# Conditioned linear layer and routed adapter FFN on one core: loads re-queued, weight pieces recut, an adapter split moved, sigmoid routing, GpSimd's work reordered

### Which function is being tuned?

```python
# first layer: one adapter slot for each of the 8 sequences
A, Bm = lora_As[itok], lora_Bs[itok]                  # (8,512,16), (8,16,512)
y = x @ W.T + b + ((x @ A) @ Bm) * 2.0
# second layer: 8 experts of rank 16, the two best are mixed
logits = y @ W_router.T                               # (1024, 8)
rw, sel = top_k(logits, 2);  rw = softmax(rw)
w = scatter of rw to the 8 experts
h = einsum('td,erd->ter', y, A_e)                     # (1024, 8, 16)
out = x + y @ W_base.T + b_base + einsum('ter,te,eor->to', h, w, B_e) * 2.0
```

### Which lines change?

The first weight block is recut: the first piece carries 128 stationary columns instead of 256, the second, on ScalarE's queue, the right part of the moving columns, and the last the other 384 stationary columns. The slot indices, the second piece and the base bias are issued on ScalarE's queue; the bias column rides with the weights. The bias sum is taken between the splits of the weight blocks. GpSimd waits for the low part of the bias sum before it splits the first half of x, puts two adapters ahead of the last block, and splits the second half after the first `split`. `stack` writes three copies of the adapter sum in one operation, and the low copy is formed after the transposition, from PSUM (`split`). The two shares of `route` come from a sigmoid of the differences, on ScalarE, in place of an exponential and three VectorE operations. The broadcast of the bias rows is issued by SyncE, the first `stack_transpose` stands ahead of `base(0, 0)`, and one warm-up matmul is added.

```diff
-IDLE = 29
+IDLE = 30
-W0_PIECES = [slice(D // 2, D + WH), slice(0, D // 2), slice(D + WH, CH)]
+CB = CH + 4
+W0_PIECES = [slice(D - P, D + WH), slice(D + WH, CB), slice(0, D - P)]
...
 # sync
-            for n, piece in enumerate(W0_PIECES):
-                sp.dma_start(wt[:, 0, piece], w[:, 0, piece]).then_inc(w0_in[n], 16)
-            sp.dma_start(idx_sb[:], idx).then_inc(idx_in, 16)
-            sp.dma_start(bcol[:], bias).then_inc(bias_in, 16)
-            for k in range(1, KB):
+            for n in (0, 2):
+                sp.dma_start(wt[:, 0, W0_PIECES[n]], w[:, 0, W0_PIECES[n]]).then_inc(w0_in[n], 16)
+            sp.dma_start(wt[:, 1, :], w[:, 1, :]).then_inc(w_in[1], 16)
+            for k in range(2, KB):
                 sp.dma_start(wt[:, k, :], w[:, k, :]).then_inc(w_in[k], 16)
-            sp.wait_ge(bsum_zero, 1)
-            sp.dma_start(bsum[0:1, 0:D], bbase).then_inc(bbase_in, 16)
...
+                if p == 0:
+                    sp.wait_ge(c_hi_done, 2)
+                    sp.wait_ge(c_lo_done, 2)
+                    for i in range(2):
+                        sp.dma_start(g_st[CROW + i:CROW + i + 1, :, :] ...).then_inc(cst_in, 16)
 # gpsimd
-            x_split(0)
+            pool.wait_ge(bsum_lo_done, 1)
+            x_split(0, range(KB - 1))
             pool.wait_ge(ab_hi_done, 2)
             pool.wait_ge(ab_lo_done, 2)
-            for b in range(NB):
-                if b == NB // 2:
-                    ...
-                    x_split(1)
...
+            put_adapter(0)
+            put_adapter(1)
+            x_split(0, (KB - 1,))
+            for b in range(2, 6):
+                put_adapter(b)
+            pool.wait_ge(ht_lo_done, 1)
+            x_split(1, range(KB))
+            put_adapter(6)
+            put_adapter(7)
 # scalar
+            act.dma_start(idx_sb[:], idx).then_inc(idx_in, 16)
+            act.dma_start(wt[:, 0, W0_PIECES[1]], w[:, 0, W0_PIECES[1]]).then_inc(w0_in[1], 16)
+            act.wait_ge(bsum_zero, 1)
+            act.dma_start(bsum[0:1, 0:D], bbase).then_inc(bbase_in, 16)
...
             hi(bs_hi[:].rearrange("p k b r -> p b k r"), ab[:, :, 1]).then_inc(ab_hi_done, 1)
-            hi(as_hl[:, :, :, 0, :], ab[:, :, 0]).then_inc(ab_hi_done, 1)
+            act.wait_ge(bsum_done, KB)
+            hi(bsum_hl[:, 0], bsum[:]).then_inc(bsum_hi_done, 1)
             for i in range(KB):
+                if i == 1:
+                    hi(as_hl[:, :, :, 0, :], ab[:, :, 0]).then_inc(ab_hi_done, 1)
...
-            def exps(p):
+            def shares(p):
                 act.wait_ge(diff_done, p + 1)
-                nc.scalar.activation(expd[:, p], diff[:, p], ACT.Exp).then_inc(exp_done, 1)
+                nc.scalar.activation(wk[:, p], diff[:, p], ACT.Sigmoid).then_inc(share_done, 1)
 # vector
+                if k == 1:
+                    dve.wait_ge(bbase_in, 16)
+                bias_sum(k - 1)
+            bias_sum(KB - 1)
             dve.wait_ge(ab_hi_done, 1)
             lo(bs_lo[:].rearrange("p k b r -> p b k r"), ab[:, :, 1], ...).then_inc(ab_lo_done, 1)
+            dve.wait_ge(bsum_hi_done, 1)
+            lo(bsum_hl[:, 1], bsum[:], bsum_hl[:, 0]).then_inc(bsum_lo_done, 1)
...
             def stack(p):
-                link(nc.vector.tensor_tensor(h_sum[:, p], t_banks(p)[:, :, TC:TA], part[:, p, :, TC:TA], ALU.add))
-                for at in (0, LROW):
-                    last = nc.vector.tensor_copy(hs[:, :, at:at + R].bitcast(F32R), h_sum[:, p])
-                nc.vector.tensor_tensor(hs[:, :, HROW:HROW + R].bitcast(F32R), h_sum[:, p],
-                                        hs[:, :, 0:R], ALU.subtract).then_inc(stack_done, 1)
+                nc.vector.tensor_tensor(
+                    copies.rearrange("p t (l c) -> p t l c", l=3)[:, :, :, 0:R],
+                    t_banks(p)[:, :, None, TC:TA].to_broadcast([P, 2, 3, R]),
+                    part[:, p, :, None, TC:TA].to_broadcast([P, 2, 3, R]), ALU.add).then_inc(stack_done, 1)
+            def split(p):
+                rows = slice(HROW, CROW)
+                dve.wait_ge(ht_done, p + 1)
+                nc.vector.scalar_tensor_tensor(
+                    out=h_t[rows, p], in0=t_banks(p)[rows, :, 2 * TA:2 * TA + P], scalar=SCALING,
+                    in1=h_t[rows, p].bitcast(F32), op0=ALU.mult, op1=ALU.subtract).then_inc(ht_lo_done, 1)
             def route(p):
...
-                link(nc.vector.tensor_scalar(den[:, p], expd[:, p], 1.0 / SCALING, 1.0 / SCALING, ...))
-                link(nc.vector.reciprocal(wk[:, p, :, 0], den[:, p]))
-                link(nc.vector.tensor_tensor(wk[:, p, :, 1], wk[:, p, :, 0], expd[:, p], ALU.mult))
...
             stack(0)
+            split(0)
             stack(1)
+            split(1)
             route(0)
...
 # tensor
             router(0)
             router(1)
+            stack_transpose(0)
             base(0, 0)
-            stack_transpose(0)
+            slots(0)
             base(0, 1)
-            slots(0)
             stack_transpose(1)
```

More of the change, by code:

```diff
@@ L57, with build @@
 PIECES = [(j, slice(0, HT)) for j in range(NB - 1)] + [(NB - 1, slice(0, HT // 2)), (NB - 1, slice(HT // 2, HT))]
-def build(nc, x, w, tbl, idx, bias, bbase, bt, out):
+def build(nc, x, w, tbl, idx, bbase, bt, out):
     with ExitStack() as ctx:
@@ L66, in sem @@
             return ctx.enter_context(nc.semaphore(name))
-        wt = sb("wt", [P, KB, CH])
+        wt = sb("wt", [P, KB, CB])
         xt = sb("xt", [P, HALVES, KB, HT])
@@ L246, in _, with x_split @@
                            allow_small_or_imprecise_dtypes=True).then_inc(const, 1)
-            def x_split(h):
-                for k in range(KB):
+            def x_split(h, ks):
+                for k in ks:
                     pool.wait_ge(x_hi_done, h * KB + k + 1)
@@ L251, in x_split, with put_adapter @@
                                             ALU.subtract).then_inc(x_lo_done, 1)
-            x_split(0)
-            pool.wait_ge(ab_hi_done, 2)
-            pool.wait_ge(ab_lo_done, 2)
-            for b in range(NB):
-                if b == NB // 2:
[L260 to L265, removed]
-                    x_split(1)
+            def put_adapter(b):
                 if b >= 2:
@@ L300, in _ @@
                    ps[:, 2 * i + 1:2 * i + 2, D - WH:WH].to_broadcast([P, 2, TC])).then_inc(m_hi_done, 1)
[L301 to L308, removed]
             act.wait_ge(g_done, 1)
@@ L314, in _, with x1_hi @@
                 hi(bsum_hl[0:1, 0, s * WH:(s + 1) * WH], ps[0:1, C_BANK + s, 0:WH]).then_inc(c_hi_done, 1)
+            def x1_hi(k):
+                hi(x_hi[:, 1, k, :], xt[:, 1, k, :]).then_inc(x_hi_done, 1)
             def take_part(p):
@@ L332, in weighted_hi @@
                    t_banks(p)[:, :, 2 * TA:2 * TA + P]).then_inc(hw_hi_done, 1)
+            act.wait_ge(x_in[1], 32)
+            x1_hi(0)
+            x1_hi(1)
             take_part(0)
+            x1_hi(2)
+            x1_hi(3)
             take_part(1)
             stack_t(0)
+            act.wait_ge(bt_in, 16)
+            nc.scalar.activation(bt_hi[:], btt[:], ACT.Copy, scale=SCALING).then_inc(bt_hi_done, 1)
             stack_t(1)
-            exps(0)
-            exps(1)
+            shares(0)
+            shares(1)
             weighted_hi(0)
@@ L345, in _ @@
             stack_t(3)
-            exps(2)
-            exps(3)
+            shares(2)
+            shares(3)
             weighted_hi(2)
@@ L364, in _ @@
             nc.vector.memset(idle[:], 0.0).then_inc(idle_zero, 1)
-            for n, c in enumerate((slice(D // 2, D), slice(0, D // 2))):
+            for n, c in ((0, slice(D - P, D)), (2, slice(0, D - P))):
                 dve.wait_ge(w0_in[n], 16)
                 nc.vector.tensor_copy(wt_hi[:, 0, c], wt[:, 0, c]).then_inc(w0_hi_done, 1)
[L368 to L384, removed]
@@ L385, in _, with bias_sum @@
-            dve.wait_ge(bias_in, 16)
-            dve.wait_ge(bbase_in, 16)
-            for k in range(KB):
+            def bias_sum(k):
                 if k > 0:
                     dve.wait_ge(bsum_done, k)
-                nc.vector.scalar_tensor_tensor(out=bsum[:], in0=wt[:, k, D:CH], scalar=bcol[:, k:k + 1],
+                nc.vector.scalar_tensor_tensor(out=bsum[:], in0=wt[:, k, D:CH], scalar=wt[:, k, CH:CH + 1],
                                                in1=bsum[:], op0=ALU.mult, op1=ALU.add).then_inc(bsum_done, 1)
+            for s in range(2):
+                dve.wait_ge(wc_hi_done, s + 1)
+                c = slice(D + s * WH, D + (s + 1) * WH)
+                lo(wt_lo[:, 0, c], wt[:, 0, c], wt_hi[:, 0, c]).then_inc(wc_lo_done, 1)
@@ new lines, in _ @@
+            dve.wait_ge(w0_hi_done, 2)
+            lo(wt_lo[:, 0, 0:D], wt[:, 0, 0:D], wt_hi[:, 0, 0:D]).then_inc(w_lo_done, 1)
+            dve.wait_ge(const, 1)
+            nc.vector.tensor_copy(ones_r[:], ones[:]).then_inc(ones_rounded, 1)
+            for k in range(1, KB):
+                dve.wait_ge(wc_hi_done, k + 2)
```

(50 more changed lines are left out.)

35 lines of the change are left out of this document (15 added, 20 removed).

### Where does the old version spend its time?

One profiled execution on the slowest core, in us unless ns is written; L12 is line 12 of the kernel. 1 busy time (PEld: TensorE's weight loads), 2 busy tenths in 40 slices (PEclk: granted clock), 3 DMA queues, 4 the chain that ended last, 5 costly groups with the idle time before them and its releaser, 6 DMA issues.

```text
span 71.3 us, 1137 instructions
## 1 busy us (share of the span) xinstructions
PE 64.2 (90%) x392; PEld 58.2 (82%) x392; DVE 45.3 (64%) x130; ACT 22.5 (32%) x53; POOL 17.9 (25%) x30
## 2 busy tenths in 40 slices
PE   4999999999979949996199999999999999999950
PEld 4989999999969749985188888999888888898940
DVE  0056299991999997389988862033589987232530
ACT  5150785059999962130030302022410010200000
POOL 6700000019999003899800000110000000000000
PEclk9999999999999999999999999999999999999999
DMA  0999999749910004565100000000120430303352
GB/s 1 266 230 383 413 284 298 267 128 278 356 57 0 0 0 109 130 146 138 48 9 5 0 0 0 0 0 0 46 101 0 193 115 0 147 0 147 147 221 74
DMA packets 4825, 8.45 MB, mean 118 GB/s; under 512 B 843, under 2 KB 2379, under 8 KB 4820
## 3 DMA queue, kind: packets, MB, share of 16 engines
q1 hardware_dynamic: 4468, 7.31, 31.5%
q10 hardware_dynamic: 288, 1.05, 4.5%
q0 software_dynamic: 64, 0.02, 0.2%
HBM read 5.26 MB, written 2.10 MB: 103 GB/s over the span
## 4 chain that ended last, share of the span: by engine, by line
PE 53%; DVE 18%; DMA 16%; ACT 5%; SPq 3%; issue 1%
PE ps L624 27%; DMA xt<-x_t 10%; PE ps L575 8%; DMA wt<-w_chunks 7%; DVE h_stack L427 6%; DVE m_lo L362 4%; PE ps L577 3%; ACT x_hi L274 3%; PE ps L633 3%; PE ps L639 3%; PE ps L641 3%; PE ps L640 3%; DVE bsum_hl L362 3%; DVE bs_lo L362 2%; DVE rt L362 2%; SPq L199 2%
## 5 line engine op out<-in xcount | busy, mean ns | idle before, releaser
L250 POOL TENSOR_TENSOR x_lo<-xt,x_hi 128x512 fp32r<-128x512 f32 x8 | 11.3, 1444 | 12.4 <-ACT x_hi L274 12.4
L624 PE MATMUL ps<-x_hi,m_lo 128*128 128x512 f32 (+1 forms) x36 | 10.1, 379 | 0.0
L575 PE MATMUL ps<-rt,x_hi 128*128 128x304 f32 x32 | 8.3, 344 | 1.1 <-DVE rt L362 1.1
L624 PE MATMUL ps<-x_hi,m_hi 128*128 128x512 f32 (+1 forms) x36 | 9.1, 373 | 0.0
L624 PE MATMUL ps<-x_lo,m_hi 128*128 128x512 f32 (+1 forms) x36 | 8.9, 368 | 0.0
L472 DVE TENSOR_TENSOR xt<-ps,xt 128x512 f32<-128x512 f32 (+1 forms) x9 | 5.6, 628 | 4.7 <-PE ps L641 4.7
L503 PE MATMUL ps<-wt_hi 128*128 128x324 f32 x32 | 7.7, 357 | 0.1
L577 PE MATMUL ps<-rt,x_lo 128*128 128x152 f32 x32 | 7.5, 234 | 0.0
L362 DVE TENSOR_TENSOR wt_lo<-wt,wt_hi 128x512 fp32r<-128x512 f32 (+2 forms) x9 | 5.9, 692 | 2.4 <-ACT wt_hi L274 2.4
L624 PEld LDWEIGHTS ps<-x_lo,m_hi 128*128 128x128 f32 x36 | 6.4, 188 | 1.2
L575 PEld LDWEIGHTS ps<-rt,x_hi 128*128 128x128 f32 x32 | 6.0, 188 | 1.4 <-DVE rt L362 1.4
(11 more groups left out here) (77 smaller groups left out, 105.4 us busy)
## 6 DMA issues: line engine op xcount, KB each, us to landing
out_t<-xt SPq DMA_DIRECT2D x7, 256.0 KB, 2.0
wt<-w_chunks SPq DMA_DIRECT2D x3, 580.0 KB, 5.6
xt<-x_t ACTq DMA_DIRECT2D x2, 512.0 KB, 6.1
xt<-x_t SPq DMA_DIRECT2D x2, 512.0 KB, 5.0
g_st<-g_hl SPq DMA_DIRECT2D x12, 81.0 KB, 2.1
ab<-adapters SPq DMA_DIRECT2D x8, 64.0 KB, 4.0
wt<-w_chunks SPq DMA_DIRECT2D x1, 290.0 KB, 3.0
btt<-b_t SPq DMA_DIRECT2D x1, 256.0 KB, 4.0
```

What stands on the lines that cost most here:

```text
L250: nc.gpsimd.tensor_tensor(x_lo[:, h, k, :], xt[:, h, k, :], x_hi[:, h, k, :].bitcast(F32), ALU.subtract).then_inc(x_lo_done, 1)
L575: mm(t_banks(p)[:, t, 0:2 * TA], x_hi[:, h, i, tok], op, start=(i == 0), stop=False, skip_group_check=True)
L624: mm(piece_ps(n), a[:, i, o * P:(o + 1) * P], v[:, h, i, tok], start=(m == 0), stop=False)
```

### What were the times without the change?

| what | value |
|---|---|
| time, median of 3 runs | 73.93 us (72.92 to 74.99) |
| span of the profiled execution, first to last instruction | 71.3 us (its own time is not given apart from the runs above) |
| TensorE matmul busy | 64.2 us, 90% |
| VectorE busy | 45.3 us, 64% |
| ScalarE busy | 22.5 us, 32% |
| GpSimd busy | 17.9 us, 25% |
| granted TensorE clock, mean | 1.000 of full speed |
| chain that ended last, by engine | PE 53%, DVE 18%, DMA 16%, ACT 5%, SPq 3% |

### What was predicted before the run?

TensorE was taken to bound the kernel, 90% busy at full clock, losing nearly all in waits of 2.0 and 1.1 us. 73.93 minus 2.0 (stack) minus 0.4 (front) gave 71.5 us, range 69.9 to 73.2.

### Faster or slower?

The changed kernel took 70.85 us (median of 8 runs, 69.59 to 71.35) against 73.96 us before (8 runs, 72.92 to 74.99). A second time, beside other kernels, the ratio was 0.943 (0.935 to 0.950). The profiled executions have spans of 71.3 and 68.0 us, 3.3 us apart; the second was an execution of 69.86 us.

What follows compares the result with a forecast made beforehand.

Steps and rivals of the forecast that it cites:

- The stack, forecast 2.0 us: Second pair's stacked adapter sums: TensorE's 2.0 us wait, from a copy standing 4.14 us beside GpSimd's split, goes whole.
- the new low copies ahead of the finishes: Second half of the sequences: the new splits stand ahead of the finishes with a few tenths to spare.
- The routing, forecast as nearly nothing: Each route: four VectorE operations saved lie under TensorE's base matmuls and give nearly nothing.
- The front, forecast 0.4 us: Ahead of the first router: GpSimd becomes the limit, x comes 0.5 to 1 us earlier; 0.4 us gained net.
- The way to slower: GpSimd's second split holds first-route operations; second-half routers wait about 3 us, first router 0.8 late: about 75.7 us; over 2% slower 0.05.

### Why was the prediction right?

The kernel went from 73.96 to 70.85 us (ratio 0.953, 0.945 to 0.962), where 71.5 us with 69.9 to 73.2 was forecast. The main cause is the one that was named: TensorE no longer waits 2.0 us for the second pair's stacked adapter sums, which a VectorE copy of 128x32 had delayed by standing 4.14 us beside GpSimd's split of x. That this copy was held by GpSimd's split is shown by moving the split alone, which took the 2.0 us wait away. By the spans of the profiles, 71.3 and 68.0 us, 2.1 of the 3.3 us won came behind the first router and 1.2 us ahead of it. The forecast had 2.0 and 0.4. That 2.0 and 2.1 agree is partly luck, since the stack did not keep its 2.0 us alone and a term put at nothing made up for it; the first two points say how.

- **The stack, forecast 2.0 us: the wait right, its return too high.** The wait is gone and the stack takes 0.26 us. Each of three parts of the change does most of it alone on the old kernel: the stack that reads PSUM (ratio 0.980, no wait), GpSimd's split moved behind the stack (0.987, no wait), the bias rows issued by SyncE (0.977, wait 0.4 us). But none of them brings 2.0 us alone: what lies behind the first router shrank by 1.3, 1.4 and 1.7 us. With the new stack alone, 1.8 us were won from the first router to the third, where the second half of the sequences begins, and 0.5 lost behind it: the forecast had the new low copies ahead of the finishes there with a few tenths to spare, and with the old, longer routes TensorE waited 0.2 us for a finish. The changed kernel has no such wait, and its routes are shorter; with the old routes put back into it, it has that wait again.
- **The routing, forecast as nearly nothing, wrong by over a microsecond.** With the exponential, the reciprocal and their companions put back into the changed kernel, the part behind the first router grew from 43.3 to 44.5 us (ratio 0.975; the changed kernel with 256 columns in the first piece, on the same chip, had 0.956). Four VectorE operations more in each route make TensorE wait at the second weighted transposition (0.4 us) and for a finish of the second half (0.2 us), and a pair of transpositions right behind a wait took 0.44 instead of 0.22 us. The step that failed was to call the routes covered by TensorE's base matmuls. In the kernel before they were, with TensorE 2.0 us late at the stack; with the split moved alone that wait was gone, and a weighted transposition waited 0.3 us. The 1.2 us are not the four operations' alone: in that run the way to the 0.4 us wait also goes through a difference held beside GpSimd's split (1.07 us) and the low part of a 128x512 operand (0.60 us), which the change itself put between the first two routes. In return the change runs six more base matmuls (1.4 us) ahead of each of the first two weighted transpositions. The diff shown has neither of these moves, the forecast priced neither, and neither was tried alone.
- **The front, forecast 0.4 us, measured 1.2.** The step was right in kind: GpSimd's chain became the limit (at the first router TensorE waits 0.8 us for its last split of x, and no longer 1.1 us for VectorE), and x came forward by 0.93 us, within the 0.5 to 1 us forecast. It was mis-sized in how much slower GpSimd would be: its chain was put at 19.3 to between 25.4 and 26.7 us, less the advance of x, and it ran from 18.46 to 24.43, that is 5.97 us instead of 6.1 to 7.4. (These terms add up to between 0.3 us lost and 1.5 gained, not to the 0.8 lost and 1.2 gained of the forecast.) From ScalarE's first operation on x to the first router it is 10.53 us in place of 10.80, so x's earlier landing is 0.9 of the 1.2 us, and the work behind it 0.3 at most (10.42 to 10.80 us in four profiles with the old order). With the loads back on SyncE alone, x landed 0.7 us later and the first router followed by 0.7 us (70.86 us, beside 70.05 us on the same chip for the new queues with 256 columns in the first piece); but with the new queues x's landing varied by 1.1 us from profile to profile, so how much of the 0.9 us is the queue, and how much the recut pieces and the bias that rides with the weights, stays open. 256 instead of 128 columns in the first piece made no difference that could be measured.
- **GpSimd's wait for the bias low part** earns its place by the rows, though the times don't separate it: without it, the low parts of adapters and bias took 1.42 and 1.92 instead of 0.69 and 0.79 us, and the first router came 11.39 instead of 10.53 us after ScalarE's first operation on x. It is stricter than it need be: with one of the four blocks of x split ahead of it, TensorE doesn't wait at the first router at all (9.61 us), and the kernel took 69.31 us beside 69.96 us for the changed one on the same chip (overlapping intervals).
- **The way to slower did not happen, though its mechanism exists.** It was that the second split, now beside the first route, would hold the route's small operations. It does: the difference of the first route took 1.06 instead of 0.17 us. But only one operation is held, to the end of one GpSimd block, not for 4.14 us, and with the shorter route TensorE has no wait from it. With the old routing the same hold did cost something: in the old kernel with the split moved, differences in 0.94 instead of 0.16 us and a one-hot pair in 1.04 instead of 0.38 came with a 0.3 us wait at a weighted transposition.

What the runs say about the hold itself. A VectorE operation that reads one operand from PSUM and one from SBUF was not held beside GpSimd's split (0.26 us in its middle). A copy from SBUF to SBUF (4.14 us), and an operation with two SBUF inputs (1.06 us), were. The Trainium skill, "SBUF — State Buffer", section "Who interferes with whom", states the same division: two SBUF inputs against a GpSimd operation that reads SBUF contend, as do copies in the mode with two ports, and the loser waits for a whole instruction. The traces agree with one instruction where the copies were put back into the changed kernel (1.23 to 1.26 us, four of GpSimd's blocks taking 5.03), and differ in the kernel before, where one copy was held through three ends of blocks, 4.14 us; in which mode the copies ran, no trace shows. That the copy rounds is not the reason (1.23 us with rounding, 1.24 without). With the two transfers that GpSimd issued ahead of its split given to SyncE, the two copies together took 2.29 us, each held to the end of one block, but the split then also started 1.4 us earlier; which of the two matters stays open. An idle GpSimd in place of the issue was not tried.

### What carries over to other kernels?

An operation that is never waited for may owe that to a larger wait ahead of it: before its cost is called covered, take the big wait out of the timeline and lay the rest again. Where GpSimd works beside VectorE, look at where VectorE's operands lie; giving one operand from PSUM instead of SBUF took the hold away here without moving GpSimd's work. When a change moves the limit from one engine to another, look at once for work that the new limit could do earlier, in the gap that the old one leaves. And where a load's landing varies from one execution to the next, compare stretches that begin at the landing: here they agreed to 0.02 us over seven profiles whose loads landed 0.7 us apart.

### What was not expected of the hardware?

A copy of 128x32 that takes about 0.18 us was held 4.14 us, through three boundaries between GpSimd's 1.25 us operations, right after GpSimd had issued two transfers; in the three other kernels where such copies stood beside the split, each got through at the next boundary. And the same loads landed at times up to 1.1 us apart from one profile to the next with the same order of issue (x between 13.7 and 14.8 us in nine profiles), more than most of the parts of this change are worth.
